# Three constant products of TensorE ahead of the first turn of the own probabilities

### Which function is being tuned?

```python
x = x + L0_xattn(norm(x), ctx)      # 8 heads of 64, softmax over 2048 context rows
x = x + L0_attn(norm(x))            # gated linear attention, a scan over 128 rows
x = x + L0_ffn(norm(x))             # attention among the 64 rows with the highest gate
x = x + L1_xattn(norm(x), ctx, ctx) # one head of 512 over the context
x = x + L1_attn(norm(x))            # 16 heads of 32, causal:
    # scores = dot*dot / (|q|^2 + |k|^2 - 2*dot + eps), masked; softmax; @ v; @ w_out + b_out
x = x + L1_ffn(norm(x))             # 16 experts of 128: relu(x @ keys) * sigmoid(x @ sel) @ values
```

### Which lines change?

One line is added, ahead of the first turn of the own probabilities: three products of the identity with itself, into bank 6.

```diff
@@ -2037,6 +2037,7 @@
                     ins = mm(PS[:, 1, tile(m)], a_v[:, tile(m)], a_pt[:, m, :], True, True)
                 return ins
 
+            stay_warm(3, 6)
             turn_own_probs(0, 0)
             pe.wait_ge(esel_in, 16)
             for k in range(KD):
```

### What does the profiler show before the change?

How to read it: one execution, slowest core, us unless ns; L and a number is a source line. 1 busy time by engine, 2 the same in 40 slices (tenths; PEclk the granted TensorE clock), 3 DMA queues, 4 the chain that set the end, 5 groups by cost and what they waited for, 6 DMA issues and landing times.

```text
span 248.8 us, 4602 instructions; the slowest of 8 cores (243.5 to 248.8 us)
## 1 busy us (share of the span) xinstructions
PE 239.2 (96%) x1827; PEld 195.1 (78%) x1827; DVE 136.4 (55%) x303; ACT 120.6 (48%) x284; POOL 52.5 (21%) x66
## 2 busy tenths in 40 slices
PE   7999999999999999999999999899999998998995
PEld 7878889888888888888887887666798797766752
DVE  0569363837047678668623694626355563576222
ACT  2178356347252666777734429843432522654120
POOL 1000600000000000009200414089558120280000
PEclk9999999999999999999999999999999999998589
DMA  5995700000000500199799976370069999999400
GB/s 122 278 318 73 235 0 4 1 0 0 3 0 0 169 0 3 24 231 283 236 253 326 277 236 172 97 198 3 0 124 306 272 267 245 244 237 309 161 3 11
DMA packets 24037, 35.59 MB, mean 143 GB/s; under 512 B 4208, under 2 KB 10432, under 8 KB 24016
## 3 DMA queue, kind: packets, MB, share of 16 engines
q1 hardware_dynamic: 23584, 34.52, 49.7%
q10 hardware_dynamic: 432, 0.79, 1.1%
HBM read 35.24 MB, written 0.07 MB: 142 GB/s over the span
## 4 chain that ended last, share of the span: by engine, by line
PE 85%; DVE 8%; ACT 5%; issue 2%; POOL 0%; DVEq 0%; POOLq 0%; ACTq 0%
PE PS L1437 71%; PE PS L1462 11%; PE PS L2081 4%; ACT c_p L853 1%; DVE c_pt_lo L992 1%; DVE bn L965 1%; DVE c_max L1280 1%; ACT gsig L758 0%; DVE a_p L1377 0%; ACT c_pt_hi L631 0%; ACT a_p L914 0%; ACT gsig L764 0%; DVE a_dot L1358 0%; ACT gsig L765 0%; DVE gate_junk L1187 0%
## 5 line engine op out<-in xcount | busy, mean ns | idle before, releaser
L992 DVE TENSOR_TENSOR kst<-PS,kst 64x512 fp32r<-64x512 f32 x32 | 22.0, 689 | 23.2 <-ACT kst L631 22.6
L631 ACT ACTIVATE kst<-PS 64x512 fp32r<-64x512 f32 x32 | 19.0, 592 | 12.9 <-PE PS L1437 12.4
L688 ACT ACTIVATE probs<-PS,negmax 128x512 f32<-128x512 f32 x32 | 21.6, 687 | 4.7 <-DVE negmax L1031 4.7
L1029 DVE TENSOR_REDUCE negmax<-PS 128x1 f32<-128x512 f32 x32 | 19.9, 680 | 1.4 <-PE PS L1437 1.3
L573 POOL CAST gwv_hi<-gwv 128x512 fp32r<-128x512 f32 x4 | 2.5, 612 | 80.3 <-DMA gwv<-in_L_attn_Wv 80.3
L1437 PE MATMUL PS<-wkv_hi,ct_hi 128*128 128x512 f32 x48 | 19.1, 397 | 0.0
L1437 PE MATMUL PS<-wkv_lo,ct_hi 128*128 128x512 f32 x48 | 18.7, 390 | 0.0
L1437 PE MATMUL PS<-wkv_hi,ct_lo 128*128 128x512 f32 x48 | 18.7, 389 | 0.0
L1437 PE MATMUL PS<-ct_hi,wkv_hi 128*128 128x512 f32 x48 | 18.0, 396 | 0.3 <-DVE wkv_lo L992 0.2
L1437 PE MATMUL PS<-ct_lo,wkv_hi 128*128 128x512 f32 x48 | 18.0, 394 | 0.0
L1462 PE MATMUL PS<-ident,probs 128*128 128x128 f32 x128 | 17.8, 273 | 0.0
(11 more groups left out here) (378 smaller groups left out, 521.9 us busy)
## 6 DMA issues: line engine op xcount, KB each, us to landing
e_val<-in_L_ffn_values SPq DMA_DIRECT2D x4, 1024.0 KB, 12.9
cx<-in_ctx SPq DMA_DIRECT2D x2, 1536.0 KB, 11.4
ctx_in<-in_ctx SPq DMA_DIRECT2D x3, 768.0 KB, 8.5
wq_x<-in_L_xattn_Wq SPq DMA_DIRECT2D x1, 1024.0 KB, 13.7
wo_x<-in_L_xattn_Wo SPq DMA_DIRECT2D x1, 1024.0 KB, 5.9
gwv<-in_L_attn_Wv SPq DMA_DIRECT2D x1, 1024.0 KB, 8.2
gwg<-in_L_attn_Wg SPq DMA_DIRECT2D x1, 1024.0 KB, 14.4
gwo<-in_L_attn_Wo SPq DMA_DIRECT2D x1, 1024.0 KB, 17.7
```

The source lines that it names most:

```text
L631: return act.activation(out_ap, in_ap, ACT.Copy, scale=scale)
L688: act.activation(probs[:, j, :], PS[:, j, :], ACT.Exp, bias=negmax[:, n:n + 1], accum_out=sums[:, n, j:j + 1]).then_inc(exp_done, 1)
L992: return dve.tensor_tensor(out_ap, full, high.bitcast(F32), ALU.subtract)
L1029: ins = dve.tensor_reduce(negmax4[:, n, j:j + 1], PS[:, j, :], AX.X, ALU.max, negate=True)
```

### How long did it take before?

| | us |
|---|---|
| median of three timed runs | 251.36 |
| lowest, highest of the three | 250.99, 255.06 |
| the profiled execution | 250.56 |
| its span on the slowest core (core 1) | 248.8 |
| TensorE busy on that core | 239.2 (96%) |
| VectorE, ScalarE, GpSimd busy | 136.4, 120.6, 52.5 |

### What was predicted before the run?

The slowest core bounds the kernel, losing TensorE's clock for about 10 us. Its span of 245.4 us plus 1.76 around it gives 247.2, the median less 3.4 gives 248.0; forecast the middle, 247.6 us, range 246.4 to 250.9.

### What happened to the run time?

The edit saved 1.6% of the run time.

The changed kernel takes **247.12 us** in the median of five runs (246.92 to 247.20), the kernel before 251.36 (250.69 to 255.49). The ratio is 0.9844, with a 95% interval of 0.9826 to 0.9861: 1.6% faster, and the interval excludes no change. The forecast was 247.6. In some executions some cores show other, lower clock levels for long stretches whatever the kernel, and the time is some per cent longer; these are called disturbed here, and the ratios leave out what ran over 1.5% longer than the fastest of its kernel.

What follows compares the result with a forecast made beforehand.

Steps and rivals of the forecast that it cites:

- The fall costs 3.49 us in a core: From first own-probability turn to last matmul: TensorE at half clock about 10 us makes core 1 3.49 us longer than core 3.
- Core 3 is late next, 245.4 us: At the kernel's end: without the falls core 3 is slowest at 245.4 us, so the gain is 3.4 us.
- The products are free: Between own rows and first turn: products hide in the wait for VectorE's division; direct cost 0, at most 0.83 us.
- The cover: Ahead of the first turn: TensorE's wait for VectorE's division, ending at 225.82 us, hides the products.
- The lack is small, and 0.69 us of flow are more than enough: At 224 to 228 us: six cores hold at 2.96 of 4 us busy, so 0.69 us added should hold all.
- the next thinnest stretch: At 158 to 162 us: TensorE busy 3.13 of 4 us, with the clock kept in all eight cores.
- One core is enough: Rival: the clock still falls in some core, which sets the chip's time; median 250.4 to 251.4 us, chance 0.12.
- By the median or by the profile?: Whole kernel: 247.2 us from the profiled execution or 248.0 from the median, 0.80 apart; the middle, 247.6, was forecast.
- The rule on DMA waits: Skill rule: clock falls come from DMA waits of several microseconds, so this gap isn't the cause and time is 250.6 us.
- the gap: Ahead of the first turn of own probabilities: TensorE idle 0.84 us until VectorE has written them; products shrink it to 0.01-0.15.
- the thin stretch: 224 to 228 us, just before the clock falls: TensorE busy 2.96 of 4 us, thin by one gap.

Runs made afterwards that it cites:

- one product: The changed kernel with one identity product instead of three ahead of the first turn: 246.69 us, ratio 0.9849 to the kernel before.
- six products: The changed kernel with six identity products instead of three ahead of the first turn: 247.56 us, ratio 0.9884 to the kernel before.
- first two comparisons: Two sets of executions, each running the kernel before beside four variants on one chip; the kernel before fell in 17 of 104 cores, then 11 of 56.
- first comparison: The kernel before beside variants with one or six identity products, three identity transposes, or own rows behind the first turn; kernel before 250.33 us median.
- one transpose: The changed kernel with one identity transpose instead of three products: 251.54 us, disturbed, ratio 0.9844 to the kernel before; repeated on another chip, ratio 0.9961.
- own rows later: The kernel before with the core's own rows of the residual put behind the first turn, no identity products: 251.43 us, ratio 0.9968.

### Why was the prediction right?

- *The fall costs 3.49 us in a core.* The term is too small: it measures 4.4 us (20.53 against 16.11). The prediction laid core 1 beside core 3, the one core of the six that had lost 0.9 us elsewhere (17.04). The counts agree: fallen cores end 4.1 us behind the mean of the others (248.52 against 244.39). It did no harm to the sum, which goes by the slowest of the other cores and not by this term; the chip's time gained 4.2 us from median to median (251.36 - 247.12) and 3.6 from the kernel before to one product (250.33 - 246.69).
- *Core 3 is late next, 245.4 us.* The slowest core is now at 245.5, and at 245.2 to 245.4 in the four other runs. It is not always the same core (4, 5, 1, 7 and 1), so the number is that of the latest of eight and not of core 3.
- *The products are free.* Confirmed by the turn's start, 0.06 us behind the division in both kernels, and by the 17.61 us from the own rows to the end, the same with one product. The cover was there but thin: the twelve instructions of six products delay the turn by about half a microsecond.
- *The lack is small, and 0.69 us of flow are more than enough.* Confirmed: one product, a third of that, gives no fall in 32 cores either. The argument that the six cores that held their clock bound the lack was sound. The other support, that the next thinnest stretch has 3.13 us of work, was misread (below). The stretch after was expected at about 3.6 us and has 3.79.
- *One core is enough.* The prediction took 2 chances in 8 for each core and 10% of executions without a fall. The count is 28 of 160, and all 13 undisturbed executions of the first two comparisons had a fall. At 17.5% per core, independent cores would leave 0.825^8 = 21% of executions without one, about three of thirteen; none was seen, which chance gives in 4% of cases. Whether the cores fall independently stays open.
- *By the median or by the profile?* The forecast stood between 247.2 us, the sum from the profiled execution, and 248.0, from the median. The profiled execution of the changed kernel took 247.20 and the median is 247.12, so the sum was right and the half of 0.80 us added to it was not needed. That 0.80 is not seen again: in the first comparison the kernel before has a median of 250.33 us, under the 250.56 of its profile.
- *The rule on DMA waits.* By the Trainium skill's page "TensorE: Matmul & The Clock Gate", section "HAM oscillation — how this bites in real kernels", the gap was not the cause and the time would have stayed at 250.6. The trace decides: the clock fell with no wait longer than 0.84 us near, and a fraction of a microsecond of added work stopped it.

The stretch at 158 us is thinner than 3.13 when it is taken 1.5 us later (core 3 of the kernel before):

```profile
159.50:163.50 4.00, 3.02 (x24) 2.43 (x25) 2.55 (x11) 2.32 (x8) 0.98 (x1) 1.00 0.61 146
```

No trace shows a fall there. So the clock falls in some cores at a busy time of 2.95 us and was not seen to fall at 3.02, which is too small a difference to carry the explanation alone; what else may separate the two places stays open.

What the prediction had half right is the cause. It named the gap and the thin stretch in one breath. The runs point to the stretch: with the gap cut to 0.49 us by work taken from behind it, the clock fell all the same, and with 0.58 us of it left but work added, it held. And the one transpose may not be the least that is needed; where exactly the edge is stays open, as does whether filler behind the turn serves as well.

### What carries over to other kernels?

Look at the granted clock of every core and of several executions before reading anything else: a fall that hit one core in six set the time of this eight-core kernel in every undisturbed execution of the two comparisons. And take the price of a fall against several cores, since the one beside it may be late for its own reasons. If the stretch ahead of it is thin, put in the least work that holds the clock, where TensorE waits anyway; count the instructions against the wait, because a filler that outlasts it costs part or all of its excess. Moving needed work into a gap from just behind it fills the gap and not the stretch.

### What was not expected of the hardware?

- The same work, in the same program, lost the clock in 17 of 104 cores and kept it in the rest, in one comparison on one chip. A single core's trace that shows no fall is no proof that there is none.
- A fallen core lost about the same each time: a mean clock of 0.979 and an end at 248.3 to 248.8 us in all undisturbed executions of the first comparison. With the own rows later, 8 cores lost more: 0.973, and an end at 249.6 to 250.5.
- On one chip every core had a mean clock below 0.99 in every execution, with stretches at 0.81 in the traces, and the kernel before took 254.76 us in the median. The gain of 1.6% could not be seen there. On the other chip two cores of a die were once held at 0.81 while the other two ran at 1.00.
